# The last normalisations of a fused graph layer by bn_aggr and VectorE, pair 14's second layer in other places, and one convolution point ahead of the first turned state

## What was changed

Three things are done.

- In the end, the normalisations LN1 of pairs 14 and 15 and LN2 of pair 15 take their mean and variance from bn_aggr, add eps, let GpSimd raise the variance to -1/2 alone, and are applied by VectorE as (value - mean) * rstd in one tensor_scalar per tile. Before, ScalarE applied all but the last half of them, and GpSimd made a shift. LN2 of pairs 13 and 14 stays as it was, apart from its place in the lists.
- Pair 14's second layer moves: its aggregation stands ahead of pair 15's last gate products, its first product behind them, and its second product around the second half's turned state. Pair 15's gates are applied by halves, and the second relu of each half of layer 1 goes from ScalarE to VectorE.
- The point plus(0) of pairs 2 and 3 is issued ahead of the first turned state in the body of pair 1, where it stood ahead of the adjacency's transposes.

```diff
+            def tail_scale(n, piece):
+                ts = tiles_of(piece)
+                pool.wait_ge(tail_var, n)
+                pool.tensor_tensor(rstd[:, ts], moments[:, ts, 1], minus_half[:, ts], ALU.pow).then_inc(tail_rstd, 1)
+            def tail_b2(n, piece):
+                ts = tiles_of(piece)
+                pool.wait_ge(tail_x1_ready, n)
+                pool.tensor_tensor(x1b[:, ts], x1[:, ts],
+                                   b2_row[:].unsqueeze(1).to_broadcast([P, 2 * piece[1], D]), ALU.add)\
+                    .then_inc(x1b_ready, 1)
+            tail_scale(TAIL_LN1_WHOLE, WHOLE)
+            pool.wait_ge(y2_ready, PAIRS - 2)
+            tail_b2(TAIL_LN1_WHOLE, WHOLE)
+            scale_shift(PAIRS - 1, LN2_SLOTS)
             for k in range(BP):
-                scale_shift(TAIL_LN1[k], tiles_of(HALVES[k]))
+                tail_scale(TAIL_LN1[k], HALVES[k])
             pool.wait_ge(y2_ready, PAIRS - 1)
             for k in range(BP):
-                add_b2(PAIRS + k, HALVES[k])
-            scale_shift(TAIL_LN2_WHOLE, LN2_SLOTS)
+                tail_b2(TAIL_LN1[k], HALVES[k])
+            scale_shift(TAIL_JOINT_LN2, LN2_SLOTS)
             for k in range(BP):
-                scale_shift(TAIL_LN2[k], half_slots(HALVES[k]))
+                tail_scale(TAIL_LN2[k], HALVES[k])
...
+            def last_reset(k):
+                cs = columns_of(HALVES[k])
+                act.wait_ge(r_done, PAIRS)
+                act.activation(r_t[:, cs], ps[:, GR, cs], ACT.Tanh, bias=b_rs[:], scale=0.5).then_inc(r_tanh, 1)
+            def last_update(k):
+                cs = columns_of(HALVES[k])
+                act.wait_ge(z_done, PAIRS)
+                act.activation(z_t[:, cs], ps[:, GZ, cs], ACT.Tanh, bias=b_zs[:], scale=-0.5).then_inc(z_tanh, 1)
+            def last_new(k):
+                cs = columns_of(HALVES[k])
+                act.wait_ge(w_ready, PAIRS + k)
+                act.activation(n_t[:, cs], u[:, cs], ACT.Tanh, bias=cols[:, BIH + GATE_N:BIH + GATE_N + 1])\
+                    .then_inc(n_ready, 1)
...
-            ln1_apply(last, last)
-            reset_gate(last)
-            update_gate(last)
             agg_copy(last)
+            for k in range(BP):
+                last_reset(k)
+            for k in range(BP):
+                last_new(k)
+                last_update(k)
+            gin_relu(last)
             ln2_apply(last - 2, last)
-            gin_relu(last)
-            for k in range(BP):
-                ln1_apply(PAIRS + k, TAIL_LN1[k], HALVES[k])
             for k in range(BP):
                 agg_copy(PAIRS + k, HALVES[k])
             for k in range(BP):
-                gin_relu(PAIRS + k, HALVES[k])
-            ln2_apply(PAIRS - 2, TAIL_LN2_WHOLE)
-            act.wait_ge(ln_shift, TAIL_LN2[0])
-            act.wait_ge(out_free[(PAIRS - 1) % 2], 16 * ((PAIRS - 1) // 2))
-            for t in tile_range(HALVES[0]):
-                ins = act.activation(out_tile(PAIRS - 1)[:, t, :], last_y2[:, t, :], ACT.Identity,
-                                     bias=shift[:, t:t + 1], scale=rstd[:, t:t + 1])
-            ins.then_inc(out_ready, 1)
...
             state_out(last - 1)
-            ln2_tiles(last - 1)
-            ins = ln1_tiles(last)
+            def tail_variance(n, piece, tile, eps):
+                ts = tiles_of(piece)
+                for t in tile_range(piece):
+                    ins = dve.bn_stats(st[:, t, :], tile(t))
+                ins.then_inc(tail_stats, 1)
+                dve.wait_ge(tail_stats, n)
+                for t in tile_range(piece):
+                    ins = dve.bn_aggr(moments[:, t, :], st[:, t, :])
+                ins.then_inc(tail_moments, 1)
+                dve.wait_ge(tail_moments, n)
+                dve.tensor_scalar(moments[:, ts, 1], moments[:, ts, 1], eps, None, ALU.add).then_inc(tail_var, 1)
+            def tail_apply(n, piece, dst, src):
+                dve.wait_ge(tail_rstd, n)
+                for t in tile_range(piece):
+                    ins = dve.tensor_scalar(dst[:, t, :], src(t), moments[:, t, 0:1], rstd[:, t:t + 1],
+                                            ALU.subtract, ALU.mult)
+                return ins
+            def y_tiles(n, piece):
+                return lambda t: ps[:, y_bank(n, piece), t * P:(t + 1) * P]
+            dve.wait_ge(y_turned, last)
+            tail_variance(TAIL_LN1_WHOLE, WHOLE, y_tiles(last, WHOLE), 4 * LN_EPS)
             mask(last)
-            join_halves(last, BOTH_SLOTS, ins)
             adj_diagonal(last)
+            dve.wait_ge(agg_done, last - 1)
+            dve.wait_ge(x1b_ready, last - 1)
+            tail_apply(TAIL_LN1_WHOLE, WHOLE, x1, y_tiles(last, WHOLE)).then_inc(tail_x1_ready, 1)
             dve.wait_ge(xn_hi_ready, PAIRS)
             dve.tensor_tensor(xn_lo[:], ps[:, CV, :], xn_hi[:].bitcast(F32), ALU.subtract).then_inc(xn_ready, 1)
-            new_gate(last)
+            ins = ln2_tiles(last - 1)
+            join_halves(last, LN2_SLOTS, ins)
+            last_x = xT[last % T_RING]
             for k in range(BP):
-                cs = columns_of(HALVES[k])
-                dve.wait_ge(n_ready, PAIRS + k)
-                dve.wait_ge(z_tanh, PAIRS)
-                last_x = xT[(PAIRS - 1) % T_RING]
+                n, cs = PAIRS + k, columns_of(HALVES[k])
+                dve.wait_ge(r_tanh, n)
+                dve.wait_ge(ghn_ready, PAIRS)
+                dve.scalar_tensor_tensor(u[:, cs], r_t[:, cs], 1.0, ghn[:, cs], ALU.add, ALU.mult).then_inc(u_done, 1)
+                dve.wait_ge(n_done, PAIRS)
+                dve.wait_ge(u_done, n)
+                dve.scalar_tensor_tensor(u[:, cs], u[:, cs], 0.5, ps[:, GNI, cs], ALU.mult, ALU.add)\
+                    .then_inc(w_ready, 1)
+            for k in range(BP):
+                n, cs = PAIRS + k, columns_of(HALVES[k])
+                dve.wait_ge(n_ready, n)
                 dve.tensor_tensor(d[:, cs], last_x[:, cs], n_t[:, cs], ALU.subtract).then_inc(last_d_ready, 1)
                 dve.wait_ge(last_d_ready, 1 + k)
-                dve.scalar_tensor_tensor(d[:, cs], z_t[:, cs], 1.0, d[:, cs], ALU.add, ALU.mult)\
-                    .then_inc(e_ready, 1)
-                dve.wait_ge(e_ready, PAIRS + k)
+                dve.wait_ge(z_tanh, n)
+                dve.scalar_tensor_tensor(d[:, cs], z_t[:, cs], 1.0, d[:, cs], ALU.add, ALU.mult).then_inc(e_ready, 1)
+                dve.wait_ge(e_ready, n)
                 dve.scalar_tensor_tensor(yT[:, cs], last_x[:, cs], 4.0, d[:, cs], ALU.mult, ALU.subtract)\
                     .then_inc(y_ready, 1)
             for k in range(BP):
-                ins = ln1_tiles(PAIRS + k, HALVES[k])
-                join_halves(TAIL_LN1[k], tiles_of(HALVES[k]), ins)
+                dve.wait_ge(y_turned, PAIRS + k)
+                tail_variance(TAIL_LN1[k], HALVES[k], y_tiles(PAIRS + k, HALVES[k]), 4 * LN_EPS)
+            dve.wait_ge(agg_done, last)
+            dve.wait_ge(x1b_ready, last)
+            for k in range(BP):
+                tail_apply(TAIL_LN1[k], HALVES[k], x1, y_tiles(PAIRS + k, HALVES[k])).then_inc(tail_x1_ready, 1)
+            dve.wait_ge(out_ready, last - 1)
             ln2_residual(last)
             ins = ln2_tiles(last)
-            join_halves(TAIL_LN2_WHOLE, LN2_SLOTS, ins)
+            join_halves(TAIL_JOINT_LN2, LN2_SLOTS, ins)
+            for k in range(BP):
+                cs = columns_of(HALVES[k])
+                dve.wait_ge(hidden1_done, PAIRS + k)
+                dve.tensor_scalar(hidden[:, 1, cs], hidden_psum(HALVES[k], 1), cols[:, B1 + 1:B1 + 2], 0.0,
+                                  ALU.add, ALU.max).then_inc(tail_hidden_ready, 1)
             for k in range(BP):
                 ln2_residual(PAIRS + k, HALVES[k])
                 dve.wait_ge(y2_ready, PAIRS + k)
-                for t in tile_range(HALVES[k]):
-                    ins = dve.bn_stats(st[:, t, :], last_y2[:, t, :])
-                join_halves(TAIL_LN2[k], half_slots(HALVES[k]), ins,
-                            slice(TILES, TILES + 2))
-            dve.wait_ge(ln_shift, TAIL_LN2[1])
+                tail_variance(TAIL_LN2[k], HALVES[k], lambda t: last_y2[:, t, :], LN_EPS)
             dve.wait_ge(out_free[(PAIRS - 1) % 2], 16 * ((PAIRS - 1) // 2))
-            for t in tile_range(HALVES[1]):
-                ins = dve.tensor_scalar(out_tile(PAIRS - 1)[:, t, :], last_y2[:, t, :], rstd[:, t:t + 1],
-                                        shift[:, t:t + 1], ALU.mult, ALU.add)
-            ins.then_inc(last_out_ready, 1)
+            for k in range(BP):
+                tail_apply(TAIL_LN2[k], HALVES[k], out_tile(PAIRS - 1), lambda t: last_y2[:, t, :])\
+                    .then_inc(last_out_ready, 1)
...
-                pe.wait_ge(x1_ready, n)
+                if n < PAIRS - 1:
+                    pe.wait_ge(x1_ready, n)
+                else:
+                    pe.wait_ge(tail_x1_ready, n - PAIRS + 2)
...
```

(118 more changed lines are left out.)

1 line of the change is left out of this document (added).

## The computation

```python
def layer0(x, mask):                       # mask = adj, x: (32, 256, 128)
    xc = transpose(x)
    h = relu(bn1(conv1d(xc, conv1_w)))     # 1 tap
    h = bn2(conv1d(h, conv2_w, pad=8))     # 17 taps
    x_conv = transpose(relu(h + xc))
    s = x @ w_se.T + b_se                  # 3 features
    A = exp(-squared_distances(s)) * mask
    x_nmp = A @ relu(x @ w_msg.T + b_msg)
    gi = concat(x_conv, x_nmp) @ w_ih.T + b_ih
    gh = x @ w_hh.T + b_hh
    r = sigmoid(gi_r + gh_r); z = sigmoid(gi_z + gh_z)
    n = tanh(gi_n + r * gh_n)
    return (1 - z) * n + z * x

def layer1(x, adj):
    h = (1 + eps) * x + adj @ x
    return relu(h @ W1 + b1) @ W2 + b2

x = layernorm(x + layer0(x, adj))          # "LN1" below
x = layernorm(x + layer1(x, adj))          # "LN2" below
```

## Baseline

| | |
|---|---|
| median of 3 runs | 436.55 us |
| the profiled execution | 435.79 us |
| its span | 434.0 us |
| TensorE (PE) busy | 409.9 us, 94% |
| VectorE (DVE) busy | 339.4 us, 78% |
| ScalarE (ACT) busy | 264.4 us, 61% |
| GpSimd (POOL) busy | 122.4 us, 28% |
| chain that ended last | PE 41%, DVE 36%, ACT 10%, issue 7%, POOL 6% |
| mean granted clock of TensorE | 0.988 of full speed |

### Profiler output for the unedited kernel

The page is one execution under the profiler, slowest core; times in us unless marked ns, Lnnn a source line. Parts: engine busy times, 40 slices in busy tenths (PEclk is TensorE's granted clock), DMA queues, the critical chain, the costliest instruction groups (busy, mean ns, idle before and its releaser), DMA issues.

```text
span 434.0 us, 7275 instructions
## 1 busy us (share of the span) xinstructions
PE 409.9 (94%) x2510; PEld 362.5 (84%) x2510; DVE 339.4 (78%) x738; ACT 264.4 (61%) x505; POOL 122.4 (28%) x313
## 2 busy tenths in 40 slices
PE   7999879999999999999999999999999999999884
PEld 7899768898889888898889888888889888888653
DVE  6898857688868988688868988688877977685765
ACT  3567365566675657566675757656675755646464
POOL 5221031150505114150504214150503315150334
PEclk9999969999999999999999999999999999999998
DMA  8502001020201102020200202010010101000001
GB/s 225 200 25 75 0 26 48 2 72 26 72 26 36 62 2 72 26 72 26 72 27 25 74 2 72 26 49 26 17 57 0 61 14 51 24 2 24 2 24 48
DMA packets 14921, 19.47 MB, mean 45 GB/s; under 512 B 1011, under 2 KB 10630, under 8 KB 14758
## 3 DMA queue, kind: packets, MB, share of 16 engines
q1 hardware_dynamic: 14590, 17.77, 12.9%
q10 hardware_dynamic: 168, 1.12, 0.7%
q0 software_dynamic: 128, 0.13, 0.3%
HBM read 14.82 MB, written 4.19 MB: 44 GB/s over the span
## 4 chain that ended last, share of the span: by engine, by line
PE 41%; DVE 36%; ACT 10%; issue 7%; POOL 6%; DVEq 0%; POOLq 0%
PE ps L1193 6%; PE ps L1407 6%; PE ps L1195 6%; PE ps L1194 6%; POOL d L541 5%; DVE yc L911 5%; PE ps L1424 3%; ACT n_t L657 2%; DVE v_t L878 2%; DVE u L965 2%; DVE yT L975 2%; DVE d L973 2%; DVE u L968 2%; PE ps L1363 2%; PE ps L1374 2%
## 5 line engine op out<-in xcount | busy, mean ns | idle before, releaser
L1193 PE MATMUL ps<-v_hi,w_hi 128*128 128x256 f32 x272 | 82.8, 305 | 1.1 <-ACT ghn L644 0.6
L541 POOL TENSOR_TENSOR d<-xT,n_t 128x512 f32<-128x512 f32 x15 | 22.9, 1529 | 211.8 <-ACT n_t L657 211.8
L1194 PE MATMUL ps<-v_lo,w_hi 128*128 128x256 f32 x272 | 78.0, 287 | 0.0
L1195 PE MATMUL ps<-v_hi,w_lo 128*128 128x256 f32 x272 | 77.9, 286 | 0.0
L1193 PEld LDWEIGHTS ps<-v_hi,w_hi 128*128 128x128 f32 x272 | 52.0, 191 | 4.8 <-DVE v_lo L883 3.3
L1194 PEld LDWEIGHTS ps<-v_lo,w_hi 128*128 128x128 f32 x272 | 52.0, 191 | 0.5
L1195 PEld LDWEIGHTS ps<-v_hi,w_lo 128*128 128x128 f32 x272 | 52.0, 191 | 0.0
L623 ACT ACTIVATE v_hi<-v_t 128x552 fp32r<-128x552 f32 (+1 forms) x32 | 19.4, 606 | 24.4 <-DVE v_t L849 22.2
L604 ACT ACTIVATE expd<-ps 128x1024 f32<-128x1024 f32 x16 | 16.4, 1024 | 28.7 <-PE ps L1363 28.7
L911 DVE SCALAR_TENSOR_TENSOR yc<-m_pm,ls,yc 128x512 f32<-128x512 f32 x48 | 33.7, 743 | 0.0
L1465 PE MATMUL ps<-gin,hidden 128*128 128x128 f32 x256 | 31.2, 275 | 0.9 <-ACT hidden L683 0.9
(11 more groups left out here) (192 smaller groups left out, 1080.1 us busy)
## 6 DMA issues: line engine op xcount, KB each, us to landing
adj_nat<-in_adj_dram SPq DMA_DIRECT2D x16, 512.0 KB, 3.4
x_nat<-in_x_dram SPq DMA_DIRECT2D x16, 256.0 KB, 2.7
out_dram<-late SPq DMA_DIRECT2D x15, 256.0 KB, 2.1
late<-in_L_gnn_conv_w_dram ACTq DMA_DIRECT2D x1, 1088.0 KB, 5.5
ih_nat<-in_L_gnn_w_ih_dram SPq DMA_DIRECT2D x1, 384.0 KB, 6.1
gin<-in_L_gnn_W_dram SPq DMA_DIRECT2D x2, 128.0 KB, 5.7
out_dram<-late SPq DMA_DIRECT2D x2, 128.0 KB, 1.7
hh_nat<-in_L_gnn_w_hh_dram SPq DMA_DIRECT2D x1, 192.0 KB, 7.2
```

What stands on the lines that cost most here:

```text
L541: pool.tensor_tensor(d[:], xT[i % T_RING][:], n_t[:], ALU.subtract).then_inc(d_ready, 1)
L1193: pe.matmul(dst, w_hi[:, block_, :], moving_hi, start=start, stop=False)
L1194: pe.matmul(dst, w_hi[:, block_, :], moving_lo, start=False, stop=False)
L1195: return pe.matmul(dst, w_lo[:, block_, :], moving_hi, start=False, stop=stop)
```

## On the chip

Run time went down by 1.1%.

The kernel after takes 432.05 us (median of 4 runs, 431.20 to 432.97); the kernel before took 437.10 us beside it (median of 4 runs, three of which give the 436.55 us above). The ratio is 0.989, 95% interval 0.985 to 0.994: 5.05 us less, or 4.5 us less than the 436.55 us. The profiled execution took 431.27 us with a span of 429.5 us, 4.5 us shorter than before.

A forecast was written before the change was run, and what follows sets the result against it. TensorE was taken to bound the loop and a chain through all engines the end; 436.55 less 2.1 us at the loop's start and 2.1 us in the tail gave 432.4 us, range 430.4 to 434.8 us.

The forecast's parts named there:

- the early point: Start of the loop: plus(0) issued ahead of the first turned state fills about 1.8 us of TensorE's idle time; brings 2.1 us.
- the end: Tail behind the loop, a chain through all engines: pair 14's moved work, new statistics and applies bring 2.1 us together.
- The step that failed: Body of pair 1: with the point moved ahead, transposes wait only for the exponential and begin 2.8 us earlier.
- more if the clock stays up: Body of pair 1: transposes begin over 2.8 us earlier if TensorE's granted clock, 0.57 before, holds; extra not sized.
- VectorE gives back: Behind the exponential, split of x, a convolution pair and the mask stand in a row, leaving 2.1 of 2.8 us.
- the early gain would last: Loop: the 2.1 us won at its start lasts to the end, since TensorE sets the loop.
- The halves' aggregation: Tail: begins near 420.9 us, 1.5 us earlier, as pair 14's output product moves into the wait for the statistics.
- delayed the gates: Tail: pair 14's aggregation, done in the wait for xn_lo, holds the gates back by about 0.4 us.
- half tiles through the gates: Tail: working through the gates by half tiles gives the 0.4 us delay back, with 0.2 us over.
- The very end: Last steps: shorter GpSimd work before the last apply, bn_aggr, shared relus and VectorE applies give about 0.6 us.
- the places: Tail: pair 14's aggregation moves into the wait for xn_lo, its product into that for the statistics; aggregation 1.5 us earlier.
- The other side: Tail: VectorE becomes the bound, losing 2.5 us; early point brings only 1 us; 438.0 us; slower by over 1%: 0.03.

## Looking back

### Why the prediction was right, and where its reasons were not

**The size.** 432.4 us with a range of 430.4 to 434.8 us was forecast, as 2.1 us from the early point and 2.1 us from the end, off the 436.55 us of the kernel before; 432.05 us was measured, against 437.10 us beside it, ratio 0.989 (0.985 to 0.994). ScalarE computes one exponential for each pair, and its starts divide the traces. The span fell by 4.5 us: 2.58 us between the exponentials of pairs 0 and 2, where the early point acts, and 1.94 us behind pair 15's, the last, where the end acts. The forecast for the early point was near for a reason that failed (below), and the one for the end by two errors that cancel. Each part run alone kept its stretch: with the point alone 434.68 us, with the new end alone 434.74 us, against 436.63 us. "Within 1%" was given 0.52 and "faster by over 1%" 0.45; the median came out 1.1% below, on the line between the two as far as the interval tells.

**The main cause: an idle time of TensorE closed, and with it a clock that stays up.** Before, TensorE waited 2.86 us for the first turned state, and its granted clock then was 0.57 over six microseconds, that is mostly its lower level of 1.2 GHz. Behind the wait the four transposes took 1.11 us, the distances 1.22 us and the point 3.2 us; at the upper level they take 0.66, 0.74 and 1.9 us. With the point in the idle time the wait is 1.08 us and the clock 1.00. The Trainium skill has this ("TensorE: Matmul & The Clock Gate", What's actually happening): the array's default state is throttled, and activity releases the throttle. The trace agrees: 0.57 behind the idle time, 1.00 with it filled.

**The step that failed: where the point's gain comes from.** The prediction took it from work leaving the busy stretch, so that the adjacency's transposes could begin 2.8 us earlier, "more if the clock stays up". The transposes did begin 3.45 us earlier. But when the same point was computed twice, once in the idle time without effect and once more in its old place, pair 0 to pair 2 took 49.77 us, against 52.29 us before and 49.70 us with the point moved. The kernel did more work than before and was 2.8 us faster (433.87 against 436.63 us). So keeping the clock up is enough for 2.5 of the 2.6 us, and with the clock up the work taken away is worth 0.07 us more. What it would be worth with the clock down was not run. Taken away, it leaves waits for the exponential (0.62 us) and for VectorE: counted from pair 0's exponential, the mask starts at 29.69 us with the point moved and at 29.74 us with it computed twice, because VectorE's list behind the exponential sets it. That last step the prediction had, as what "VectorE gives back"; it was sized at 0.7 us (2.8 less 2.1). Measured, it took back about 1.0 us of the moved point's lead (3.55 us at the transposes, 2.58 us at pair 2's exponential) and nothing of the twice computed point's (2.51 and 2.52 us), so nearly the whole of the work's part.

One execution points the same way without any move. With the new end alone and the point in its old place, one of ten executions had a mean granted clock of 0.997 and took 431.50 us, as little as the kernel after (431.20 us at its fastest); the other nine, at 0.987 to 0.994, took 432.93 to 437.49 us. Its trace was not kept, so in which stretch its clock stayed up is not shown.

**It lasts to the end.** The prediction said that the early gain would last, since TensorE sets the loop. Pairs 2 to 15 took 315.78 us before and 315.70 us after: right.

**The halves' aggregation.** The first product of pair 15's second layer, done in halves, was to begin 1.5 us earlier, once pair 14's output product no longer stood ahead of it. In fact it begins 1.87 us earlier (18.03 against 19.90 us from the last exponential), because the moved aggregation of pair 14 delayed the gates by 0.08 us (9.40 against 9.32 us from the last exponential) and not by 0.4 us: VectorE's x1 was ready before the product ahead of it had ended. With half tiles through the gates the first half's yT comes 0.5 us earlier (13.63 against 14.14 us), where 0.2 us was forecast. The gates by halves were not run apart from the rest.

**The very end.** Forecast 0.6 us less behind that aggregation, in fact 0.07 us (11.63 against 11.70 us, within the rounding of the spans). The shorter way to the last apply is there: from the last bn_stats to it 1.33 us, before 1.81 us. It is spent ahead of it: the output product of the halves waits for a relu that VectorE can do only behind pair 14's statistics, at 421.25 us, and so starts 4.01 us behind the halves' aggregation, 3.46 us before the change. The overestimate here and the underestimate in the paragraph above nearly cancel, which is luck; the 2.1 us for the end was right as a sum (1.94 us), not in its terms.

**What of the end did it.** With bn_aggr and the shorter way through GpSimd undone, the end took 1.35 us more (31.01 against 29.66 us). With pair 14's layer in its old places it took 0.69 us more (30.35 us). The prediction had these two the wrong way round: most of its 2.1 us was put down to the places. Which share is bn_aggr's and which the shorter way's was not run. VectorE as the applying engine is not among the causes: with the old statistics, giving the halves' applies back to ScalarE made the end 0.34 us shorter. Whether it would with bn_aggr too was not run.

**The other side.** A slower time was given 0.03, by VectorE becoming the bound in the end. VectorE does hold the second relu there, but that costs half a microsecond, not 2.5 us; pair 15's mask begins 0.46 us later (4.58 against 4.12 us from the last exponential), and its product still begins in time, so that xn_lo starts as before (8.58 against 8.57 us).

### What to carry to other kernels

A wait of TensorE can cost more than its length, when the rows behind it show a lower granted clock: look at the clock of the next microseconds before sizing what a filler is worth, and test it by filling the wait with work that is thrown away. When an operation is moved out of a busy stretch, ask what the next engine in the chain was waiting for; here the mask began at the same time with or without it. In a chain of small steps at the end, bn_aggr and one addition in place of six small operations, and one operation of GpSimd in place of three, count at each use (1.33 against 1.81 us from the last bn_stats to the last apply), but the engine that gets all the small work then holds the next step.

### What the runs showed of the hardware

One body of the loop can be granted different clocks in different executions. The kernel with pair 14 in its old places has the same instructions as the kernel after up to the end, and the same waits in pair 1, but its profiled execution shows, over the same six microseconds,

```profile
60.00:66.00 6.00, 5.38 (x26) 4.45 (x25) 4.43 (x15) 3.91 (x8) 3.67 (x16) 0.72 0.28 66
```

a clock of 0.72 and not 1.00, and pair 0 to pair 2 takes 50.32 us and not 49.71 us. Its clock fell at 62.5 us, behind the waits of 1.08 us and 0.62 us that are left. So these do not always go by without a lower clock. How often is not shown, since one trace of each kernel was kept, but the means over a whole execution differ too: the kernel after had 0.988 to 0.999 in four executions (431.20 to 432.97 us), the one with the point moved alone 0.992 to 0.996 (433.78 to 434.81 us), and the one with the point computed twice, which has no wait for the exponential, 0.995 to 0.998 (433.72 to 434.01 us). That may be why its median of 433.87 us is 0.8 us below the 434.68 us with the point moved alone, though it does more work.

A VectorE operation took twice its time beside one of GpSimd. In the body of pair 1 after, the step `ev` (a sum of two SBUF tensors ahead of the convolution) took 1.47 us (0.72 us in the same body before), while GpSimd's add of b2 ran from 65.44 to 66.71 us; it ended 0.61 us behind that add. Before, the add ran from 65.77 us, beside VectorE operations that read PSUM, which took their usual time. The Trainium skill has this ("SBUF — State Buffer", Who interferes with whom): a VectorE instruction with two SBUF inputs contends with a GpSimd instruction that reads SBUF, and one with a single SBUF input, outside the 2-port modes, doesn't. By that rule, the trace agrees. It may be a part of why the early point's lead of 3.0 us at the message product (68.46 against 65.43 us) shrank to 2.5 us at the next exponential: behind `ev`, TensorE's next point waited 0.23 us for ScalarE. No run moved the add, so its price is not shown.
